# Moving the first level of a three-way bf16 split from GpSimd to ScalarE and VectorE, and a normalisation the other way

## The chip, the cores and the metric

The kernel runs on one core of one Trainium2 chip. The metric is device time in microseconds of one execution; the number compared is the median over several executions. The profile is that of one execution, taken by the hardware profiler; its span runs from the first to the last instruction.

## The reference

The input X has 16 batches of 256 tokens of 128 features. One attention layer with 16 heads of 8 features follows, its weights being inverse squared distances, then a quantised linear layer; each is added to its input and normalised.

```python
Xn = (X - mu) / sqrt(var + 1e-5)
P = Xn @ W_in.T + b_in                      # per head: Q, K, V, G of 8 features each
sq = q2 + k2.T - 2 * Q @ K.T                # q2, k2: sums of squares over a head
W = (1e-4 + sqrt(max(sq, 0))) ** -2
W = W / (1e-4 + sum(W))
x = layernorm(X + X + (G * (W @ V)) @ W_out.T + b_out)
lhs_scale = max(abs(x)) / 127 per row; rhs_scale = max(abs(rhs)) / 127 per column
x = layernorm(x + round(x / lhs_scale) @ round(rhs / rhs_scale) * lhs_scale * rhs_scale)
```

## The kernel before, in words

The work goes in NG = 8 steps of GB = 2 batches each. Step s computes the distances and weights of its own two batches, and beside that prepares the operands of step s + 1 and finishes rows of steps s - 1, s - 2 and s - 3. Every engine has its own queue, an order written out by hand in a function `step(s)`; the cases s = 0, s = 1 and s >= 2 are written separately, and a tail follows the last step. Engines meet by semaphores alone.

The distances of the reference are large differences of products, so Q, K and the sums q2 and k2 are each split into three bf16 numbers, whose sum is the fp32 value (LEVELS = 3). The path of one batch to its operands is this:

1. TensorE transposes the normalised rows into the PSUM tile `pm` (`x_transpose`, L728), ScalarE copies them to `xnT` (`evict_xT`, L324), TensorE projects q and k into `pm` (`project_qk`, L740).
2. ScalarE reads `pm` twice in `qk_evict` (L588): squares into `squares` (L594), a copy into the first 512 columns of the fp32 tile `rest` (L595).
3. TensorE sums the squares per head into `pm` (`head_sums`, L749), VectorE copies these into the last 256 columns of `rest` (`evict_head_sums`, L1007 to L1012).
4. GpSimd splits (`split`, L505 to L516): cast to bf16 (L510), subtract (L513), cast (L510), subtract and cast (L516), each over 128x768.
5. SyncE sends the parts to DRAM and fetches them back in the order of the operands `qop` and `kop` (`send` L369, `fetch` L383).
6. In the meantime TensorE projects v and the gates into `pm` (`project_vg`, L759), which VectorE (batches 2 to 7) or ScalarE evicts (`evict_vg`, L301). `pm` is one tile: the next batch's `x_transpose` waits until the gates of this one are evicted.

The split of the very first batch is VectorE's own (`split_first_batch`, L1014).

With the operands there, TensorE computes distances in 8 pairs of heads a batch (`distances`, L769) into two PSUM tiles in turn; VectorE clamps each pair into `wts` (`clamp`, L1022, L1031); ScalarE takes ln and then sigmoid of units of four pairs (L629, L634), which gives the root of a weight; each change between ln and sigmoid loads a table. GpSimd squares quarters of a batch in place (`square`, L488, L493); the last few squares are VectorE's (55, 57, 59, 61; L1102) and ScalarE's (62). TensorE applies the weights to the values (`weigh`, L790), VectorE evicts the sums (`evict_sums`, L313), TensorE turns them (`tokens_first`, L814), VectorE gates them (`gate`, L1034).

The rows of a step then go through the projection out (`project_out`, L831), statistics, normalisation, quantisation, `q_transpose`, `feed_forward`, a second sum and second statistics, nearly all on VectorE. The last normalisation of the output rows is ScalarE's four activations (`normalise_out`, L597 to L602), which need a bias: VectorE's reduction of means (L1073) times the inverse deviation, a product of four columns on GpSimd (`negative_bias`, L501 to L503). SyncE stores the rows from the single tile `z` (`store_out`, L424).

GpSimd's order in a step s >= 2 is: split, three squares, split, one square, the product, four squares. The first one to eight squares still belong to the step before.

Of the kernel before, what the change touches and what calls it, by code (L numbers as in the profile page):

```python
# [29 lines left out]
ALU = mybir.AluOpType  # L30
# [7 lines left out]
GB = 2  # L38
# [32 lines left out]
SPLIT_STEPS = 3  # L71
# [9 lines left out]
def attention_block(nc, X, W_in, b_in, W_out, b_out, rhs, out):  # L81
# [9 lines left out]
    with ctx:  # L91
# [145 lines left out]
        values_ok, vg_ev, split_ok = sem("values_ok"), sem("vg_ev"), sem("split_ok")  # L237
# [97 lines left out]
        def _(sp):  # L335
# [56 lines left out]
            def step(s):  # L392
# [7 lines left out]
                elif s == 1:  # L400
                    load_values(s - 1)
                    send(s * GB + 1, 1)
                    fetch(s * GB + 1, s * (GB * PAIRS), operand_moves(s * GB + 1, 1), op_in[1])
                    load_normalised(s + 1, 1)
                    send((s + 1) * GB, 0)
                    load_normalised(s + 2, 0)
                    fetch((s + 1) * GB, s * (GB * PAIRS) + PAIRS, operand_moves((s + 1) * GB, 0), op_in[0])
                    load_residual(s - 1)
                else:
                    if s >= 1:  # L410
                        load_normalised(s + 1, 1)
                    load_values(s - 1)
                    send(s * GB + 1, 1)
# [3 lines left out]
                    if s + 1 < NG:  # L417
                        send((s + 1) * GB, 0)
                        load_normalised(s + 2, 0)
                    load_residual(s - 1)  # L420
                    if s + 1 < NG:
                        fetch((s + 1) * GB, s * (GB * PAIRS) + PAIRS, operand_moves((s + 1) * GB, 0), op_in[0])
# [47 lines left out]
        def _(pool):  # L470
# [30 lines left out]
            def negative_bias(r, w):  # L501
                pool.wait_ge(inv_ok, r + 2)
                nc.gpsimd.tensor_tensor(w.nb, w.nu, w.rs[1], ALU.mult).then_inc(nb_ok, 1)  # L503

            def split(g):  # L505

                pool.wait_ge(sums_ok, g + 1)
                pool.wait_ge(parts_out, 16 * STORES * g)
                for l in range(LEVELS - 1):
                    nc.gpsimd.tensor_copy(parts[:, l, :], rest[:, :]).then_inc(split_step, 1)  # L510
                    pool.wait_ge(split_step, (g - 1) * SPLIT_STEPS + 2 * l + 1)
                    if l < LEVELS - 2:
                        nc.gpsimd.tensor_tensor(rest[:, :], rest[:, :], parts[:, l, :], ALU.subtract).then_inc(split_step, 1)  # L513
                        pool.wait_ge(split_step, (g - 1) * SPLIT_STEPS + 2 * l + 2)
# [3 lines left out]
            def step(s):  # L518
# [25 lines left out]
                else:  # L544
# [8 lines left out]
                    if s >= 3:  # L553
                        negative_bias(s - 3, F_MAIN[s % 2])
# [852 lines left out]
```

## Time and profile before

| What | Value |
|---|---|
| Median of three executions | 394.61 us (390.9 to 395.27) |
| The profiled execution | 393.13 us |
| Its span | 391.2 us |
| Mean granted TensorE clock | 0.891 |
| Busy: TensorE, VectorE, ScalarE, GpSimd | 299.2, 302.2, 316.8, 316.3 us |
| Longest lines of the chain that ended last | GpSimd squares L493 13%, VectorE clamps L1031 7%, operand loads 7%, weighing L808 6%, sigmoids L634 5% |

PE is TensorE's matmuls, PEld its weight loads, DVE is VectorE, ACT ScalarE, POOL GpSimd, and SPq SyncE's queue of DMAs. L12 is line 12 of the kernel. Of the busy share of an engine, only what lies in a stage where that engine ends last is time of the kernel; a share of 81% over the span may be 99% in one stage and 40% in another. `x15` is the number of instructions of a group.

### The profile page before, as it was taken

What the parts mean: (1) busy time and instruction counts of PE and PEld (TensorE: products, weight loads), DVE (VectorE), ACT (ScalarE), POOL (GpSimd) and SP (SyncE); (2) the same over time, 40 slices, a digit from 0 to 9 for tenths busy, and PEclk for the clock granted to TensorE, in tenths of its full rate; (3) what the DMA queues carried; (4) which work ended last, traced back from release to release, by engine and by line L of the source; (5) the groups of instructions that cost most, each with busy time, mean ns of one, the idle gap of its engine ahead of it and who ended that gap; (6) DMA issues with size and microseconds to landing.
All of it is one profiled execution on the core that took longest, in us unless ns stands there. A gap on an engine that the chain in (4) does not pass through costs nothing.

```text
span 391.2 us, 6014 instructions
## 1 busy us (share of the span) xinstructions
PE 299.2 (76%) x2216; PEld 159.2 (41%) x2216; DVE 302.2 (77%) x691; ACT 316.8 (81%) x234; POOL 316.3 (81%) x165
## 2 busy tenths in 40 slices
PE   1487989985987978988878877869798778639850
PEld 0133444443343544544434534444445344424430
DVE  6585567567586689968995799659958996896986
ACT  1322789999978898799999999998889999996603
POOL 5408999999897999789999999999889986493400
PEclk9999999999597997898999999987979958957965
DMA  7233567738551825065516651585146560000001
GB/s 208 74 113 95 165 204 228 206 84 191 129 138 54 223 89 152 3 189 162 151 39 178 177 147 39 160 186 143 52 137 148 149 163 2 27 28 0 10 19 54
DMA packets 35510, 46.13 MB, mean 118 GB/s; under 512 B 2719, under 2 KB 27555, under 8 KB 33104
## 3 DMA queue, kind: packets, MB, share of 16 engines
q1 hardware_dynamic: 34954, 45.50, 42.1%
q8 instruction: 17, 0.28, 0.3%
q10 hardware_dynamic: 528, 0.26, 0.2%
q14 instruction: 11, 0.09, 0.1%
HBM read 30.54 MB, written 15.20 MB: 117 GB/s over the span
## 4 chain that ended last, share of the span: by engine, by line
DVE 23%; PE 22%; POOL 21%; ACT 12%; DMA 9%; issue 8%; SPq 4%; ACTq 0%; DVEq 0%
POOL wts L493 13%; DVE wts L1031 7%; DMA kop<-parts 7%; PE av_ps L808 6%; ACT wts L634 5%; SPq L390 3%; PE sq_ps L785 3%; POOL rest L513 3%; POOL parts_sb L516 3%; POOL parts_sb L510 3%; PE pm L745 2%; ACT wts L629 2%; DMA sums<-parts_sb 2%; DVE y L1084 2%; PE fm L837 2%
## 5 line engine op out<-in xcount | busy, mean ns | idle before, releaser
L493 POOL TENSOR_TENSOR wts<-wts 128x2048 f32<-128x2048 f32 x59 | 211.7, 3614 | 17.8 <-ACT wts L634 17.8
L1031 DVE TENSOR_SCALAR wts<-sq_ps 128x1024 f32<-128x1024 f32 x128 | 150.9, 1213 | 31.0 <-PE sq_ps L785 30.5
L629 ACT ACTIVATE wts<-wts 128x4096 f32<-128x4096 f32 x32 | 114.8, 3612 | 8.5 <-DVE wts L1031 8.4
L634 ACT ACTIVATE wts<-wts 128x4096 f32<-128x4096 f32 x32 | 114.8, 3617 | 0.1
L785 PE MATMUL sq_ps<-qop,kop 78*128 78x256 bf16 x512 | 86.1, 314 | 25.9 <-DVE wts L1031 14.3
L808 PE MATMUL av_ps<-wts,vg 128*9 128x256 f32 x960 | 70.4, 444 | 4.3 <-DVE wts L1102 2.7
L785 PEld LDWEIGHTS sq_ps<-qop,kop 78*128 78x128 bf16 x512 | 49.3, 109 | 58.5 <-DVE wts L1031 25.1
L808 PEld LDWEIGHTS av_ps<-wts,vg 128*9 128x9 f32 x960 | 26.0, 101 | 39.3 <-issue 21.5
L510 POOL CAST parts_sb<-rest 128x768 bf16<-128x768 f32 x30 | 24.7, 825 | 21.1 <-DVE rest L1012 20.1
L299 DVE COPY avs<-av_ps 128x1024 f32<-128x1024 f32 x14 | 17.1, 1218 | 22.9 <-PE av_ps L808 22.9
L765 PE MATMUL pm<-w_vg,xnT 128*128 128x256 f32 x64 | 27.2, 515 | 3.1 <-DVE rest L1012 3.1
L745 PE MATMUL pm<-xnT,w_qk 128*128 128x256 f32 x64 | 27.9, 526 | 1.5 <-ACT xnT L296 1.5
L513 POOL TENSOR_TENSOR rest<-rest,parts_sb 128x768 f32<-128x768 f32 x15 | 24.7, 1647 | 1.2
L516 POOL TENSOR_TENSOR parts_sb<-rest,parts_sb 128x768 bf16<-128x768 f32 x15 | 24.7, 1645 | 1.2
L726 PE MATMUL av_ps<-ident,avs 128*128 128x128 f32 x120 | 18.6, 306 | 7.8 <-DVE avs L299 7.2
L726 PE MATMUL pm<-ident,xin 128*128 128x128 f32 x32 | 8.0, 341 | 15.8 <-ACT xin L578 7.6
L594 ACT ACTIVATE squares<-pm 128x512 f32<-128x512 f32 x16 | 9.4, 587 | 13.2 <-PE pm L746 13.2
L726 PEld LDWEIGHTS av_ps<-ident,avs 128*128 128x128 f32 x120 | 15.5, 158 | 10.6 <-DVE avs L299 9.6
L497 POOL TENSOR_SCALAR wts<-wts,mv,std 128x128 f32<-128x128 f32 x24 | 18.7, 800 | 0.0
L755 PE MATMUL pm<-squares,head_sel 128*16 128x256 f32 x64 | 12.4, 473 | 7.6 <-ACT rest L595 7.6
L296 ACT ACTIVATE vg_stage<-pm 128x128 f32<-128x128 f32 (+1 forms) x30 | 7.1, 310 | 10.4 <-PE pm L766 10.4
L765 PEld LDWEIGHTS pm<-w_vg,xnT 128*128 128x128 f32 x64 | 11.7, 229 | 9.4 <-DVE rest L1012 6.6
(166 smaller groups left out, 384.4 us busy)
## 6 DMA issues: line engine op xcount, KB each, us to landing
qop<-parts SPq DMA_DIRECT2D x15, 576.0 KB
kop<-parts SPq DMA_DIRECT2D x45, 192.0 KB
parts<-parts_sb SPq DMA_DIRECT2D x32, 192.0 KB, 2.3
vg<-vg_stage SPq DMA_DIRECT2D x16, 272.0 KB, 2.2
vg<-vg SPq DMA_DIRECT2D x8, 544.0 KB, 8.4
xres<-in_L_attn_X SPq DMA_DIRECT2D x8, 256.0 KB, 3.0
out<-z SPq DMA_DIRECT2D x7, 256.0 KB, 2.3
xin<-xn SPq DMA_DIRECT2D x12, 128.0 KB, 7.0
```

The costliest lines, as they stand in the source:

```text
L493: nc.gpsimd.tensor_tensor(a, a, a, ALU.mult).then_inc(w_pool, 1)
L510: nc.gpsimd.tensor_copy(parts[:, l, :], rest[:, :]).then_inc(split_step, 1)
L513: nc.gpsimd.tensor_tensor(rest[:, :], rest[:, :], parts[:, l, :], ALU.subtract).then_inc(split_step, 1)
L516: nc.gpsimd.tensor_tensor(parts[:, l + 1, :], rest[:, :], parts[:, l, :], ALU.subtract).then_inc(split_ok, 1)
L629: nc.scalar.activation(a, a, ACT.Ln, scale=LN_SCALE).then_inc(ln_ok, 1)
L634: nc.scalar.activation(a, a, ACT.Sigmoid, scale=-0.5, bias=SIG_BIAS).then_inc(sig_ok, 1)
L726: return nc.tensor.transpose(dst, src, idn)
L745: nc.tensor.matmul(a, w_qk[:, side, :], xnT[:, :], start=True, stop=False)
L765: nc.tensor.matmul(a, xnT[:, n * PART:(n + 1) * PART], wv, start=True, stop=False)
L785: last = nc.tensor.matmul(sq_ps[p % 2][:, c:c + T], kop[b][:, h * T + n * PART:h * T + (n + 1) * PART], qop[b][:, h * T:(h + 1) * T], star ...
L808: last = nc.tensor.matmul(w.av[32 * j:32 * j + VW, c, :], vg[u][:, b * TT + kt, h * VW:(h + 1) * VW], wts[u][:, at:at + T], start=(kt == 0 ...
L1031: nc.vector.tensor_scalar(wts[u][:, at:at + PAIR], sq_ps[p % 2][:, :], SQ_FLOOR, None, ALU.max).then_inc(sq_ok, 1)
```

## The change

- The first bf16 level is written by others. ScalarE's copy in `qk_evict` goes to `parts[:, 0]` (bf16) in place of `rest`, and waits for the stores of the previous split in place of that split. VectorE subtracts that level from `pm` into `rest` (`subtract_high`, new). For the head sums VectorE writes the first level and then the difference. GpSimd's `split` keeps two of four instructions. `split_first_batch` loses the same two.
- The last normalisation of the rows of steps 0 to 4 is GpSimd's (`normalise_out`, four tensor_scalar with mean and inverse deviation), in place of the product `negative_bias` there and ScalarE's four activations. VectorE's reduction L1073 goes.
- Most queues have another order.

```diff
             def split(g):
                 pool.wait_ge(sums_ok, g + 1)
+                pool.wait_ge(values_ok, g + 1)
                 pool.wait_ge(parts_out, 16 * STORES * g)
-                for l in range(LEVELS - 1):
-                    nc.gpsimd.tensor_copy(parts[:, l, :], rest[:, :]).then_inc(split_step, 1)
-                    pool.wait_ge(split_step, (g - 1) * SPLIT_STEPS + 2 * l + 1)
-                    if l < LEVELS - 2:
-                        nc.gpsimd.tensor_tensor(rest[:, :], rest[:, :], parts[:, l, :], ALU.subtract).then_inc(split_step, 1)
-                        pool.wait_ge(split_step, (g - 1) * SPLIT_STEPS + 2 * l + 2)
-                    else:
-                        nc.gpsimd.tensor_tensor(parts[:, l + 1, :], rest[:, :], parts[:, l, :], ALU.subtract).then_inc(split_ok, 1)
+                nc.gpsimd.tensor_copy(parts[:, 1, :], rest[:, :]).then_inc(split_step, 1)
+                pool.wait_ge(split_step, g * SPLIT_STEPS)
+                nc.gpsimd.tensor_tensor(parts[:, 2, :], rest[:, :], parts[:, 1, :], ALU.subtract).then_inc(split_ok, 1)
...
-            def negative_bias(r, w):
+            def normalise_out(r, w):
                 pool.wait_ge(inv_ok, r + 2)
-                nc.gpsimd.tensor_tensor(w.nb, w.nu, w.rs[1], ALU.mult).then_inc(nb_ok, 1)
+                for n in range(w.n):
+                    last = nc.gpsimd.tensor_scalar(w.z[:, n, :], w.z[:, n, :], w.mv[1][:, n, 0:1], w.rs[1][:, n:n + 1],
+                                                   ALU.subtract, ALU.mult)
+                last.then_inc(out_ok, 1)
...
                     square(8 * s - 1)
-                    if s >= 3:
-                        negative_bias(s - 3, F_MAIN[s % 2])
                     square(8 * s)
                     square(8 * s + 1)
+                    if s >= 3:
+                        normalise_out(s - 3, F_MAIN[s % 2])
                     square(8 * s + 2)
...
                 act.wait_ge(qk_mm, g + 1)
                 if not is_first(g):
-                    act.wait_ge(split_ok, g)
+                    act.wait_ge(parts_out, 16 * STORES * g)
                 nc.scalar.activation(squares[:, :, :], pm_qk, ACT.Square)
-                nc.scalar.activation(rest[:, 0:VALS], pm[:, 0:VALS], ACT.Copy).then_inc(values_ok, 1)
+                nc.scalar.activation(parts[:, 0, 0:VALS], pm[:, 0:VALS], ACT.Copy).then_inc(high_ok, 1)
...
+            def subtract_high(t, b):
+                g = t * GB + b
+                dve.wait_ge(high_ok, g + 1)
+                if not is_first(g):
+                    dve.wait_ge(split_ok, g)
+                nc.vector.tensor_tensor(rest[:, 0:VALS], pm[:, 0:VALS], parts[:, 0, 0:VALS], ALU.subtract).then_inc(values_ok, 1)
+
             def evict_head_sums(t, b):
                 g = t * GB + b
                 dve.wait_ge(sums_mm, g + 1)
-                if not is_first(g):
-                    dve.wait_ge(split_ok, g)
-                nc.vector.tensor_copy(rest[0:HEADSUM, VALS:VALS + T], pm[0:HEADSUM, 0:T]).then_inc(sums_ok, 1)
+                nc.vector.tensor_copy(parts[0:HEADSUM, 0, VALS:VALS + T], pm[0:HEADSUM, 0:T]).then_inc(high_sums, 1)
+                dve.wait_ge(high_sums, g + 1)
+                nc.vector.tensor_tensor(rest[0:HEADSUM, VALS:VALS + T], pm[0:HEADSUM, 0:T],
+                                        parts[0:HEADSUM, 0, VALS:VALS + T], ALU.subtract).then_inc(sums_ok, 1)
```

The new orders that the prediction speaks of, one engine's queue a line (in a step s >= 2 where nothing else is said; `p` marks work for step s + 1):

```
ScalarE  step 0: xT p0, qk p0, ln, xT p1, qk p1, ln, sigmoid, sigmoid    (was: xT, qk, ln, sigmoid, xT, ln, qk, sigmoid)
ScalarE  step 1: ln, xT p0, ln, qk p0, ln, sigmoid, xT p1, sigmoid, qk p1, sigmoid, ln, sigmoid
ScalarE  step:   ln, xT p0, ln, qk p0, ln, ln, vg p0, sigmoid, xT p1, sigmoid, qk p1, sigmoid, sigmoid, vg p1, deviations
         (was:   ln, ln, xT p0, ln, normalise_out, qk p0, ln, sigmoid, vg p0, xT p1, sigmoid, qk p1, sigmoid, sigmoid, vg p1, deviations)
VectorE  step:   clamps 0-1, inverses, normalise_sum, clamps 2-4, evict_sums, row_scales, clamps 5-6, subtract_high p0, clamp 7,
                 head sums p0, quantise, gate, clip, clamp 8, scale_product, clamp 9, second_sum, clamp 10, evict_sums, clamps 11-12,
                 statistics, evict_oT, variance, subtract_high p1, clamp 13, head sums p1, clamp 14, first_statistics, gate, variance, clamp 15
         (was:   the head sums p0 behind quantise, clip and gate; gate ahead of first_statistics)
TensorE  step:   the end is now ... distances 13-14, head_sums p1, project_out, tokens_first, project_vg p1, distance 15
SyncE    step:   load_residual, load_values, send p1, load xn, fetch p1, store_out, send p0, fetch p0, load xn
         (was:   load xn, load_values, send p1, fetch p1, store_out, send p0, load xn, load_residual, fetch p0)
Tail, VectorE:   square 55 inside step 7, ahead of its last two clamps; square 57 ahead of the inverses    (was: 55 at the end of step 7, 57 behind the inverses)
Tail, GpSimd:    squares 52, 53, 54, 56, normalise_out, 58    (was: 52, 53, 54, the product, 56, 58)
```

In VectorE's line clamps 0 to 7 are those of the first batch and 8 to 15 those of the second.

## Rows read from the trace of the kernel before

**Rows 1.** The page's busy line: us, share of the span, instructions of each engine.

```profile
PE 299.2 (76%) x2216; PEld 159.2 (41%) x2216; DVE 302.2 (77%) x691; ACT 316.8 (81%) x234; POOL 316.3 (81%) x165
```

**Rows 2.** Busy time by stretches: span, then each engine, granted clock, DMA share.

```profile
98.00:139.00 41.00, 36.77 (x271) 19.09 (x268) 26.56 (x38) 35.17 (x17) 37.16 (x18) 0.80 0.52 136
...
178.50:217.30 38.80, 31.67 (x277) 17.77 (x276) 33.06 (x70) 37.80 (x30) 38.35 (x18) 0.96 0.47 129
...
256.20:299.00 42.80, 36.23 (x283) 19.46 (x282) 33.27 (x71) 38.70 (x30) 39.70 (x20) 0.84 0.54 137
```

**Rows 3.** Timeline of GpSimd: start and duration in us, line, operation, shapes, count.

```profile
178.40 0.82 POOL L510 CAST parts_sb<-rest 128x768 bf16<-128x768 f32 x1
...
187.08 0.20 POOL L503 TENSOR_TENSOR small<-small 128x4 f32<-128x4 f32 x1
...
217.27 0.82 POOL L510 CAST parts_sb<-rest 128x768 bf16<-128x768 f32 x1
```

**Rows 4.** Groups by line and shape, GpSimd: busy us, mean ns, idle before.

```profile
L493 POOL TENSOR_TENSOR wts<-wts 128x2048 f32<-128x2048 f32 x59 | 211.7, 3614 | 17.8 <-ACT wts L634 17.8
...
L510 POOL CAST parts_sb<-rest 128x768 bf16<-128x768 f32 x30 | 24.7, 825 | 21.1 <-DVE rest L1012 20.1
L513 POOL TENSOR_TENSOR rest<-rest,parts_sb 128x768 f32<-128x768 f32 x15 | 24.7, 1647 | 1.2
...
L497 POOL TENSOR_SCALAR wts<-wts,mv,std 128x128 f32<-128x128 f32 x24 | 18.7, 800 | 0.0
```

**Rows 5.** ScalarE's timeline: two rows of step 0, each later step's first load.

```profile
41.57 0.60 ACT L594 ACTIVATE squares<-pm 128x512 f32<-128x512 f32 x1 [5.47 <-PE pm L746]
...
53.62 0.38 ACT L296 ACTIVATE xnT<-pm 128x256 f32<-128x256 f32 x1 [1.10 <-PE pm L726]
...
101.08 1.28 ACT L629 ACT_TABLE_LOAD   x1
...
142.09 1.28 ACT L629 ACT_TABLE_LOAD   x1
...
183.40 1.28 ACT L629 ACT_TABLE_LOAD   x1
...
222.28 1.28 ACT L629 ACT_TABLE_LOAD   x1
...
261.44 1.28 ACT L629 ACT_TABLE_LOAD   x1
...
303.64 1.28 ACT L629 ACT_TABLE_LOAD   x1
...
339.20 1.28 ACT L629 ACT_TABLE_LOAD   x1
```

**Rows 6.** Groups by line and shape, ScalarE: the activations of the output rows.

```profile
L600 ACT ACTIVATE z<-z,small 128x128 f32<-128x128 f32 x24 | 9.8, 480 | 0.5 <-POOL small L503 0.5
```

**Rows 7.** Groups by line and shape, VectorE: PSUM readers nearest to the new instructions.

```profile
L1012 DVE COPY rest<-pm 48x256 f32<-48x256 f32 x16 | 6.5, 409 | 6.8 <-PE pm L755 6.7
...
L1134 DVE TENSOR_TENSOR z<-fm,y 128x512 f32<-128x512 f32 x7 | 4.8, 687 | 0.2
```

**Rows 8.** Waits of VectorE, 178.5 to 217.3: us, times, longest.

```profile
DVE avs L299 <- PE av_ps L808: 4.0, 1, 4.0
DVE av_ps L1043 <- PE fm L839: 1.4, 1, 1.4
```

**Rows 9.** Timelines of SyncE and TensorE: a split's stores, distances that waited.

```profile
206.64 0.91 SPq L375 DMA_DIRECT2D parts<-parts_sb  x2
...
221.77 1.05 PE L785 MATMUL sq_ps<-qop,kop 78*128 78x256 bf16 x8 [1.88 <-DMA kop<-parts]
```

**Rows 10.** Timelines of GpSimd and VectorE at the tail.

```profile
342.44 2.16 POOL L503 TENSOR_TENSOR small<-small 128x4 f32<-128x4 f32 x1 [5.31 <-DVE small L1075]
...
342.28 2.26 DVE L1102 TENSOR_TENSOR wts<-wts 128x2048 f32<-128x2048 f32 x1
```

**Rows 11.** Waits over the whole span: VectorE's copy of the head sums.

```profile
DVE rest L1012 <- PE pm L755: 6.7, 4, 3.3
```

More of the change, by code:

```diff
@@ L928, in step @@
                     project_out(s - 2, part_1)
-                    distances(s, 1, 6, 8)
+                    tokens_first(s - 1, 0, A_MAIN[0])
                     if p:
                         project_vg(s + 1, 1)
+                    distances(s, 1, 7, 8)
             pe.wait_ge(ident_ok, 5)
@@ L1177, in step @@
                         m2 = normalise_sum(part_2)
-                    clamps(s, 0, 1, 2)
-                    if s >= 1 and 2 * s + 1 in VECTOR_VG:
-                        evict_vg(dve, by_vector, s, 1)
+                    clamps(s, 0, 2, 5)
+                    evict_sums(dve, by_vector, s - 2, 1, A_MAIN[1])
                     if f:
@@ L1183, in step @@
                         m2 = row_scales(part_2)
-                    clamps(s, 0, 2, 4)
+                    clamps(s, 0, 5, 7)
+                    if p:
+                        subtract_high(s + 1, 0)
+                    clamps(s, 0, 7, 8)
+                    if p:
+                        evict_head_sums(s + 1, 0)
                     if f:
@@ L1203, in step @@
                         m2 = statistics(part_2, 1)
-                    clamps(s, 1, 1, 2)
-                    if p and 2 * s + 2 in VECTOR_VG:
-                        evict_vg(dve, by_vector, s + 1, 0)
-                    clamps(s, 1, 2, 3)
-                    evict_sums(dve, by_vector, s - 1, 0, A_MAIN[0])
                     evict_oT(dve, by_vector, s - 2, part_1)
@@ L1212, in step @@
                         variance(part_2, 1, second_var)
-                    clamps(s, 1, 3, 6)
+                    if p:
+                        subtract_high(s + 1, 1)
+                    clamps(s, 1, 5, 6)
+                    if s == NG - 1:
+                        square(55)
                     if p:
                         evict_head_sums(s + 1, 1)
+                    clamps(s, 1, 6, 7)
+                    m1 = first_statistics(s - 2, part_1)
                     gate(s - 1, 0, A_MAIN[0])
-                    m1 = first_statistics(s - 2, part_1)
-                    clamps(s, 1, 6, 7)
                     after(m1)
@@ L1271, in _ @@
             dve.wait_ge(chain, input_statistics(lambda i: x_all[:, i, :], GT, EARLY))
+            subtract_high(0, 0)
             evict_head_sums(0, 0)
@@ L1286, in _ @@
             input_variance(GT, NB * TT)
+            subtract_high(0, 1)
             evict_head_sums(0, 1)
@@ L1332, in _ @@
             after(m_b)
+            m_b = normalise_sum(F_MAIN[0])
+            after(m_b)
+            m_b = row_scales(F_MAIN[0])
+            m_c = inverse(F_LAST[0], 0, 3)
+            after(m_b)
             quantise(NG - 2, F_MAIN[0])
-            gate(NG - 1, 1, A_LAST[1])
-            m_c = inverse(F_LAST[0], 0, 3)
-            clip(NG - 2, F_MAIN[0])
             after(m_c)
             m_c = normalise_sum(F_LAST[0])
+            gate(NG - 1, 1, A_LAST[1])
             after(m_c)
             m_c = row_scales(F_LAST[0])
+            clip(NG - 2, F_MAIN[0])
             after(m_c)
```

219 lines of the change are left out of this document (108 added, 111 removed).

## The prediction

> **What bounds the kernel now.** I read the busy line of the page first, then the chain of waits, then the busy time by stretches, then the timelines of GpSimd and ScalarE, and last the waits inside one steady step. The busy line shows no single limit: ScalarE 316.8, GpSimd 316.3, VectorE 302.2, TensorE 299.2 us of 391.2 [rows 1]. The stretches tell more. In the steady step from 178.5 to 217.3 GpSimd is busy for 38.35 of 38.80 us and ScalarE for 37.80, VectorE for only 33.06 [rows 2]. The GpSimd timeline confirms it: the second split of a step starts at 178.40 and again at 217.27, 38.87 us apart, and no row between them has idle time in front [rows 3]. That time is eight squares of 3.6 us (3.56 from start to start, as GpSimd's instructions overlap a little), two splits of 5.1 and a small product [rows 4]. So GpSimd ends last in the two steps from 178 to 256, with ScalarE less than 1 us behind. The other steps are longer for other reasons. ScalarE's first table load of a step stands at 101.08, 142.09, 183.40, 222.28, 261.44, 303.64 and 339.20 [rows 5]: 41.0, 41.3, 38.9, 39.2, 42.2 and 35.6 us. In the 41.0 one ScalarE idles 5.8 of 41.0 us, and TensorE's granted clock is 0.80 there, 0.84 in the stretch with the 42.2 one, 0.96 in the steady one [rows 2].
>
> **GpSimd, per step.** A split is four instructions: two casts of 825 ns, a subtraction of 1647 and a last one of the same shape. One cast and one subtraction leave: 0.82 + 1.65 + 0.1 of gaps, 2.55 of 5.1 us, so 5.1 a step. What comes is the last normalisation, four 128x128 tensor_scalar. The same form and shape runs 24 times in normalise_ahead on GpSimd, 18.7 us in all [rows 4], so 3.1 us for four in place of a product of 0.2 [rows 3]. A step becomes 38.9 - 5.1 + 3.1 - 0.2 = 36.7 us.
>
> **ScalarE, per step.** The four activations of the output rows leave, 1.6 us a step (9.8 us for 24) [rows 6]. The qk copy stays one instruction and only changes its output to the bf16 level. A step's work becomes 37.8 - 1.6 = 36.2. In steps 0 and 1 two pairs of ln and sigmoid are joined, which takes off two table loads of 1.28 [rows 5].
>
> **VectorE, per step.** Twice it gets subtract_high and one more head-sum instruction. No row has a bf16 second operand from SBUF, so I bound subtract_high by the nearest rows: 687 ns for a subtraction-like tensor_tensor of PSUM and SBUF, 128x512, and 409 for the small 48x256 copy out of PSUM [rows 7]. I take 0.69, since the shape and the PSUM operand are the same; below, 0.41 would be 0.6 us less per step. The second head-sum instruction is put at 0.42. That is 2 x (0.69 + 0.42) = 2.2 (the small reduction that goes I leave out), so 33.06 becomes 35.3 us busy. In the same steady step VectorE waits 4.0 us before evicting the weighed sums and 1.4 for the output projection [rows 8]; what is left of 38.80, some 0.3, are gaps in its own chains. The 4.0 hangs on TensorE, which stood at x_transpose until ScalarE had evicted vg behind a sigmoid. The new order puts that eviction ahead of the table load and the sigmoid, one load (1.28) and one sigmoid earlier, and puts more VectorE work ahead of evict_sums, so I cost the wait at nothing; if that cover is gone it is 4.0. The 1.4 stays (first_statistics now meets it in place of gate). I add 0.6 for the last clamp of a step, which now stands behind tokens_first and project_vg on TensorE. Path: 35.3 + 0.3 + 1.4 + 0.6 = 37.6. So VectorE becomes the bound, about 1 us above GpSimd's 36.7, and ScalarE waits for clamps.
>
> **The new waits.** ScalarE's qk copy now waits until the stores of the previous split have landed, not just until the split is done. Today the split's stores are issued at 206.64 and all operands are there at 221.77, 15.1 us later [rows 9]. The stores are the first part of that way, before the operands' issue, so less than half of it; ScalarE reaches the first batch's copy half a step after them and the second batch's about as soon as they land. I cost the wait at nothing, with 2 us a step above; queued behind it are the remaining sigmoids, and GpSimd's squares behind these. VectorE's subtract_high waits for ScalarE's copy; behind it in VectorE's queue stand clamps, for which TensorE's distances and ScalarE's ln wait. GpSimd's normalisation waits for inverses of VectorE's next step, as the product does today; behind it stand two squares. On SyncE load_residual moves to the front of a step: it waits for a projection of the step before, and the values' load and a send are queued behind it; the operands' fetch moves ahead of two loads and is issued some 1 us sooner. I cost both at nothing, with up to 1 us either way.
>
> **Head.** Step 0's second qk copy moves ahead of the second ln. Today ScalarE copies qk of the first batch at 41.57 and gets to the next transposed x at 53.62 [rows 5]: that chain of 12 us (head sums, values, their eviction, transpose) is covered by an ln and a sigmoid, and now only by an ln. Adding a projection and a copy to it, the second ln starts some 2 to 3 us later than today, and both sigmoids and the pooled squares come behind it. I expect ScalarE to be 4 us late at the start of step 1, the saved loads already taken off. Of that the 5.8 us of idle time in 98 to 139 [rows 2] absorb most, as the qk copies of step 1 are earlier than today. At the start of step 3 I put +1, with bounds of -2 and +4.
>
> **Sum.** Head +1.0. Step 3: 41.3 to 37.6, -3.7. Step 4: -1.3. Step 5: -1.6. Step 6 ran at a low clock with TensorE busy 36.2 of 42.8 us [rows 2], so I let it fall only to 39.5: -2.7. Step 7 has no next step to prepare: -1.0. Tail: today GpSimd stands 5.3 us before the product at 342.44, and squares 56 and 58 run only behind it [rows 10]; 56 now comes ahead of the normalisation, so the squares end 2.6 us sooner at best; I take -1.0. Together -10.3, the span 391.2 becomes 380.9. The profiled execution took 393.13, 1.93 more than its span, so 382.8. The median of the three runs shown is 394.61, 1.5 above the profiled one, so I round up to 383.
>
> **A rule that speaks against the tail.** The tail's product of four elements takes 2.16 us where the one at 187.08 takes 0.20 [rows 3], and it began at 342.44 inside a VectorE square that ran from 342.28 to 344.54 [rows 10]. The Trainium skill, SBUF — State Buffer, section SBUF: two separate sides, says that VectorE instructions with two SBUF inputs and GpSimd share one port pair, held for a whole instruction, and that whoever comes second waits. By that rule the trace agrees where GpSimd came second; no row shows VectorE coming second. Today squares 55 and 57 ran while GpSimd stood idle; square 55 now lies in step 7 beside pooled squares, and 57 ahead of the inverses. If VectorE waits out a pooled square for each, that is up to 2 x 3.6 = 7.2 us, in place of the 1.0 gained.
>
> **Rivals.**
> 1. VectorE's waits are hidden altogether, and GpSimd sets the step at 36.7. For it: 35.3 us of work is below 36.7. Against it: VectorE's queue is in order, and every clamp, the clip, the gate and the statistics wait for TensorE. Steps 3 to 7 then give -4.6, -2.2, -2.5, -4.5, -1.5, head 0, tail -2.6: -17.9, so 375.
> 2. VectorE's squares stand behind pooled ones at the tail. For it: the 2.16 us row. Against it: only one direction is shown. Two waits of about 2.5 in place of the 1.0 gain: 383 + 6 = 389. With one wait only, 386.
> 3. TensorE and the operands' loads hold the steps. For it: 0.80 to 0.84 granted clock in two of the long steps, 15 us from store to operand, and pooled squares that come later in step 1. Against it: TensorE is idle 7 of 38.8 us at 0.96. Then head +4, step 3 -3.7, steps 4 and 5 -1.3 and -1.6, step 6 and tail 0, step 7 -1: -3.6, so 389.5, about no change.
> 4. Slower: VectorE is held in subtract_high. It waits w for ScalarE's copy, twice a step, with all clamps queued behind it. VectorE has waited up to 3.3 us for the head sums on this same path [rows 11]. Ten such waits in steps 2 to 6 eat the 10.3 us gained at w = 1.0; from there on the kernel is slower. At w = 2, twice that break-even, it is +9.7: 403. Against it: the new order puts two clamps or more between the copy and the subtraction.
>
> **How the numbers follow.** Forecast 0.42, its own range 378 to 387; rival 1 0.17; rival 2 0.11; rival 3 0.16; rival 4 0.14. A measurement of this kernel can tell about 1% from no change, that is 3.9 us. Faster by over 1% (below 390.7) are the forecast, rivals 1 and 2 (together 0.70) and some of rival 3 (0.05): 0.75. Within 1% lies most of the rest of rival 3 and the weak end of rival 4: 0.13. Slower: 0.12. The range runs from 373 (rival 1 with the subtraction at 0.41) to 394 (rival 3 with its head late by 4 more), and leaves out rival 4 and the outer end of rival 1.
>
> **What would show it.** Right: splits on GpSimd of two instructions, 2.5 us; a steady step between ScalarE's first loads of 37 to 38 us; GpSimd with idle time ahead of its squares; the 4.0 us wait before the eviction of sums gone; VectorE with the smallest idle time; the first load of step 3 between 140 and 146. Wrong: steady steps of 39 us or more with waits of 1 us or more before subtract_high (rival 4), or before the distances on operands (rival 3); a GpSimd step without idle time at 36.7 (rival 1); a VectorE square in the tail that lasts over 3 us (rival 2).

## The result and the profile after

The changed kernel takes 414.56 us (median of 4 runs, 413.22 to 419.48) beside 394.94 for the kernel before in the same comparison: a ratio of 1.0521, interval 1.0464 to 1.0578. It is 5.2% slower, where 383.0 was predicted. Here and below, executions more than 1.5% above the fastest of the same kernel are left out of the ratios, but not of medians and ranges. Its profiled execution took 413.22 us with a span of 411.4, 20.2 us above the span of before. The busy line of after answers to [rows 1]:

```profile
PE 319.7 (78%) x2216; PEld 170.7 (41%) x2216; DVE 320.8 (78%) x716; ACT 307.0 (75%) x212; POOL 294.6 (72%) x150
```

GpSimd and ScalarE lost work as meant (21.7 and 9.8 us). VectorE got 18.6 us more in 25 more instructions. TensorE runs the same 2216 matmuls and is busy 20.5 us longer; its mean granted clock over the span went from 0.891 to 0.845. The busy time by stretches shows where. These are steps 3 to 6 of after, between ScalarE's first table loads (as in [rows 5]); the columns are those of [rows 2]:

```profile
145.39:187.89 42.50, 35.30 (x280) 20.25 (x280) 36.80 (x77) 36.58 (x25) 37.27 (x14) 0.88 0.49 134
187.89:229.30 41.41, 34.81 (x277) 20.26 (x276) 35.30 (x74) 36.36 (x26) 36.69 (x17) 0.88 0.46 125
229.30:276.89 47.59, 41.49 (x277) 21.89 (x276) 35.57 (x74) 36.81 (x25) 38.94 (x18) 0.71 0.40 111
276.89:321.27 44.38, 37.54 (x277) 21.20 (x276) 35.39 (x74) 36.47 (x25) 36.58 (x17) 0.81 0.39 118
```

Before, these four steps were 41.3, 38.9, 39.2 and 42.2 us [rows 5]; together they grew by 14.3. The rest: 3.3 us at the start of step 3, 2.2 in step 7 (37.8 instead of 35.6), 0.4 in the tail; the sum is the 20.2. VectorE, ScalarE and GpSimd have nearly the work that was predicted for them (35.3, 36.2, 36.7; VectorE's 36.80 in step 3 and GpSimd's 38.94 in step 5 are the furthest off), and room beside it. Only TensorE's busy time goes with the length of the step, and that with the clock: 41.49 us at 0.71, 34.81 at 0.88, where [rows 2] have 31.67 at 0.96, for nearly the same number of matmuls. Steps 2 to 6 of after as one stretch (the row of before stands with the experiments):

```profile
108.75:321.27 212.52, 180.44 (x1352) 100.43 (x1344) 169.75 (x341) 181.25 (x118) 177.82 (x74) 0.83 0.44 123
```

TensorE is idle there for 32.1 us and was for 34.0 before, so the sum of its pauses did not grow. Its busy time did, by 11.9 us from 168.6, at a mean clock of 0.83 instead of 0.91.

The single instructions have the predicted sizes too. Groups by line and shape, after; VectorE's two new ones and the copy of the head sums, now a cast, then GpSimd's split and normalisation:

```profile
L1007 DVE TENSOR_TENSOR rest<-pm,parts_sb 128x512 f32<-128x512 f32 x16 | 10.9, 680 | 6.4 <-ACT parts_sb L593 6.4
...
L1014 DVE TENSOR_TENSOR rest<-pm,parts_sb 48x256 f32<-48x256 f32 x16 | 6.7, 417 | 0.5
...
L1012 DVE CAST parts_sb<-pm 48x256 bf16<-48x256 f32 x16 | 6.6, 414 | 7.6 <-PE pm L750 7.6
...
L512 POOL CAST parts_sb<-rest 128x768 bf16<-128x768 f32 x15 | 12.4, 824 | 35.3 <-DVE rest L1014 35.3
...
L503 POOL TENSOR_SCALAR z<-z,small 128x128 f32<-128x128 f32 x20 | 15.7, 794 | 3.9 <-DVE small L1075 3.9
```

So the price is not in the size of an instruction. What has changed is who waits for it. TensorE's waits over the whole span, before,

```profile
PE sq_ps L785 <- DVE wts L1031: 14.3, 22, 1.3
PE sq_ps L785 <- DMA kop<-parts: 11.5, 6, 3.8
...
PE pm L755 <- ACT rest L595: 7.6, 6, 2.9
```

and after:

```profile
PE sq_ps L780 <- DVE wts L1032: 27.4, 33, 2.6
PE pm L750 <- DVE rest L1007: 14.0, 11, 2.0
...
PE sq_ps L780 <- DMA kop<-parts: 3.9, 2, 2.7
```

TensorE waits less for operands (11.5 to 3.9 us). That need not be the shorter split: run i5 below leaves the whole split to GpSimd and has 4.5. The waits for VectorE's clamps doubled (14.3 to 27.4). They come with the new orders: the run with the orders alone (e1 below) has 23.7, the one with the split alone (e3) 13.2. The third wait is the new one. The head sums (the line with `pm` on the left) are written over q and k in the same PSUM tile, so they can't start until q and k have been read. Before, that was ScalarE's copy. Now it is ScalarE's copy and, behind it, VectorE's subtraction. One such hand-over, in the timeline of step 4 of after (start, duration):

```profile
214.65 1.35 PE L780 MATMUL sq_ps<-qop,kop 78*128 78x256 bf16 x8
...
215.25 0.86 DVE L1057 BATCH_NORM_STATS2 small<-z 128x6 f32<-128x128 f32 x4
215.25 0.59 ACT L593 ACTIVATE parts_sb<-pm 128x512 bf16<-128x512 f32 x1
...
216.02 0.67 DVE L299 COPY o<-fm 128x512 f32<-128x512 f32 x1
216.61 0.37 DVE L1062 BATCH_NORM_AGGREGATE small<-small 128x2 f32<-128x6 f32 x4
216.90 0.66 DVE L1007 TENSOR_TENSOR rest<-pm,parts_sb 128x512 f32<-128x512 f32 x1
...
217.61 0.61 PE L750 MATMUL pm<-squares,head_sel 128*16 128x256 f32 x4 [1.62 <-DVE rest L1007]
```

ScalarE's copy ends at 215.84, and TensorE has nothing else from about 216.0. VectorE first does three things that stand ahead in its queue, then 0.66 us of subtraction, and TensorE goes on at 217.61. What follows is seen in stretches of 2 us (the last column but two is the granted clock):

```profile
214.00:216.00 2.00, 1.87 (x11) 0.81 (x10) 2.00 (x6) 1.25 (x3) 2.00 (x1) 1.00 0.62 160
216.00:218.00 2.00, 0.39 (x4) 0.12 (x4) 2.00 (x8) 2.00 (x1) 2.00 (x2) 1.00 0.48 130
218.00:220.00 2.00, 2.00 (x13) 1.48 (x9) 1.97 (x4) 2.00 (x2) 2.00 (x1) 0.76 0.12 30
220.00:222.00 2.00, 2.00 (x8) 1.50 (x8) 0.59 (x1) 2.00 (x1) 1.92 (x3) 0.50 0.00 0
222.00:224.00 2.00, 2.00 (x10) 1.66 (x10) 0.89 (x4) 0.85 (x1) 2.00 (x2) 0.50 0.00 0
```

TensorE stands for 1.6 us, its clock then falls to its lower level (0.50 of full speed, 1.2 GHz), and the projections and transposes behind the pause run at half speed with TensorE busy all the time. Half clock behind a pause shows nowhere as a wait. The stretches show that the one followed the other, not that the pause was the reason. In the steady step of before TensorE's head sums waited as long, and its clock stayed at 1.00:

```profile
198.15 0.61 PE L755 MATMUL pm<-squares,head_sel 128*16 128x256 f32 x4 [1.74 <-ACT rest L595]
```

```profile
198.00:200.00 2.00, 1.85 (x17) 1.27 (x18) 1.93 (x8) 2.00 (x2) 2.00 (x1) 1.00 0.42 131
200.00:202.00 2.00, 1.89 (x10) 0.94 (x9) 1.97 (x5) 1.98 (x2) 2.00 (x2) 1.00 0.00 0
```

### The profile page after: what moved, and what is told of

Same layout as the page of the kernel before. It is cut to its first block, busy times and chain, and to the rows that moved or that the text cites. A ratio compares the mean times of both kernels' runs of the same rounds, so it can differ in the third digit from the quotient of the medians.

```text
span 411.4 us, 6002 instructions
## 1 busy us (share of the span) xinstructions
PE 319.7 (78%) x2216; PEld 170.7 (41%) x2216; DVE 320.8 (78%) x716; ACT 307.0 (75%) x212; POOL 294.6 (72%) x150
## 4 chain that ended last, share of the span: by engine, by line
PE 46%; DVE 34%; DMA 5%; issue 5%; ACT 4%; POOL 2%; SPq 2%; ACTq 0%; DVEq 0%; POOLq 0%
PE av_ps L803 13%; DVE wts L1032 12%; PE sq_ps L780 8%; PE pm L760 5%; DMA kop<-parts 4%; PE av_ps L721 4%; DVE avs L299 4%; PE fm L832 3%; PE pm L750 3%; PE pm L740 2%; PE fm L833 2%; PE pm L721 2%; POOL wts L492 2%; PE pm L761 2%; DVE rest L1007 2%
## 5 line engine op out<-in xcount | busy, mean ns | idle before, releaser
L492 POOL TENSOR_TENSOR wts<-wts 128x2048 f32<-128x2048 f32 x59 | 213.9, 3652 | 46.6 <-ACT wts L632 46.6
L780 PE MATMUL sq_ps<-qop,kop 78*128 78x256 bf16 x512 | 89.3, 315 | 32.3 <-DVE wts L1032 27.4
L803 PEld LDWEIGHTS av_ps<-wts,vg 128*9 128x9 f32 x960 | 26.7, 103 | 38.0 <-issue 22.5
L512 POOL CAST parts_sb<-rest 128x768 bf16<-128x768 f32 x15 | 12.4, 824 | 35.3 <-DVE rest L1014 35.3
L760 PE MATMUL pm<-w_vg,xnT 128*128 128x256 f32 x64 | 29.6, 556 | 2.4 <-DVE rest L1014 2.3
L299 DVE COPY avs<-av_ps 128x1024 f32<-128x1024 f32 x14 | 17.1, 1220 | 14.6 <-PE av_ps L803 14.6
L740 PE MATMUL pm<-xnT,w_qk 128*128 128x256 f32 x64 | 26.1, 496 | 1.0 <-ACT xnT L296 1.0
L721 PE MATMUL av_ps<-ident,avs 128*128 128x128 f32 x120 | 24.5, 372 | 1.9 <-DVE avs L299 1.4
L750 PE MATMUL pm<-squares,head_sel 128*16 128x256 f32 x64 | 14.5, 546 | 14.0 <-DVE rest L1007 14.0
L721 PEld LDWEIGHTS av_ps<-ident,avs 128*128 128x128 f32 x120 | 20.1, 193 | 4.3 <-DVE avs L299 1.9
L832 PE MATMUL fm<-xres,ident 128*128 128x128 f32 x56 | 18.7, 429 | 0.8 <-DVE o L299 0.8
L503 POOL TENSOR_SCALAR z<-z,small 128x128 f32<-128x128 f32 x20 | 15.7, 794 | 3.9 <-DVE small L1075 3.9
```

Of the source, the lines that this page charges most:

```text
L299: return nc.vector.tensor_copy(dst, src)
L492: nc.gpsimd.tensor_tensor(a, a, a, ALU.mult).then_inc(w_pool, 1)
L721: return nc.tensor.transpose(dst, src, idn)
L740: nc.tensor.matmul(a, w_qk[:, side, :], xnT[:, :], start=True, stop=False)
L750: last = nc.tensor.matmul(pm[32 * side:32 * side + H, 0:T], head_sel[:, side, :], squares[:, side, :], start=True, stop=True)
L760: nc.tensor.matmul(a, xnT[:, n * PART:(n + 1) * PART], wv, start=True, stop=False)
```

## The experiments

Each ratio is to the kernel before, measured together with that run (393.6 to 394.9 us); "steps 2 to 6" is the stretch between ScalarE's first table loads of step 2 and of step 7.

**Which part of the change: the orders or the moved work?** First the new orders of all queues with the functions of before (split and normalisation unmoved), the orders of before with the split alone moved, and these with the normalisation moved too.

```
# e1_orders_only: functions of before, every step(s) as in the changed kernel
# e3_split_only: before's step(s), with
+ subtract_high(s + 1, b)   # on VectorE, one clamp ahead of evict_head_sums
# e2_functions_only: e3, and GpSimd's normalise_out(s - 3) where negative_bias stood
```

> The new orders of all queues with the old functions: GpSimd splits with four instructions, ScalarE copies fp32 into rest and normalises the output rows, VectorE touches the head sums once. Theory O (the new orders are at fault: TensorE ends a step with projection out, transposes and the values' projection in one piece, and ScalarE and VectorE wait behind it): 405 to 412 us, steps of 41 us or more, ScalarE's wait for the values' projection of 4 us still there. Theory M (the moved work is at fault: TensorE's head sums now wait for VectorE, TensorE pauses there and its granted clock falls): 392 to 398, like the kernel before, and no low clock after the head sums of the second batch.

> The old orders of all queues, with only the split's first level moved: subtract_high stands about one clamp, or one gate, ahead of the head sums' eviction; the output rows stay ScalarE's. Theory O: 384 to 391, faster than before, as GpSimd is relieved by 5 us a step. Theory M: 403 to 412, with TensorE waiting for VectorE's subtraction ahead of the head sums in every step.

> As the run with the split alone, and the last normalisation of the rows of steps 0 to 4 moved to GpSimd too, at the old place of its small product. Both theories hold this move for harmless where GpSimd has time to spare: within 3 us of the run with the split alone. If GpSimd's wait for VectorE's inverses matters, it is slower than that run by 3 us or more.

Measured: orders alone 403.72 (ratio 1.0281, 1.0229 to 1.0333); split alone 411.1 (1.0468, 1.0422 to 1.0514); both functions 408.41 (1.0392, 1.0326 to 1.0458). The orders came out between the two theories: in that run the first load of step 2 stood at 107.6 us, 6.5 late, step 7 took 39.6 us instead of 35.6, and steps 2 to 6 took 198.7, 4 less than before. The moved split alone costs 17 us, as theory M had it; the normalisation costs nothing on top of it. The parts do not add up: 10 for the orders and 17 for the split, where the whole change costs 20. Steps 2 to 6 as one stretch, before,

```profile
101.08:303.64 202.56, 168.57 (x1383) 92.66 (x1382) 161.50 (x330) 185.70 (x131) 192.20 (x86) 0.91 0.47 128
```

and with the split alone moved:

```profile
103.82:322.45 218.63, 191.05 (x1386) 102.75 (x1385) 173.82 (x351) 185.51 (x130) 170.06 (x65) 0.79 0.45 121
```

The stretch is 16.1 us longer. TensorE is busy 22.5 us longer with the same matmuls and idle 6.4 us less; the clock went from 0.91 to 0.79. Its waits in the head sums, over the whole span, are the largest of all its waits:

```profile
PE pm L751 <- DVE rest L1008: 22.2, 16, 2.7
```

**Which property of the moved split: VectorE's work or the hand-over?** Two edits of the kernel with the split alone moved: the subtraction over 32 of 512 columns (the rest of the remainder left out), and the hand-over removed.

```
# f1_short_subtract
- tensor_tensor(rest[:, 0:VALS], pm[:, 0:VALS], parts[:, 0, 0:VALS], subtract)
+ tensor_tensor(rest[:, 0:32], pm[:, 0:32], parts[:, 0, 0:32], subtract)
# f2_no_handover: ScalarE also copies pm to rest in fp32; VectorE: rest -= parts[:, 0]
- pe.wait_ge(values_ok, g + 1)
+ pe.wait_ge(high_ok, g + 1)
```

> The kernel before with the split alone moved (411.1 us, 17 us over before), in which VectorE's subtraction of the high part takes only 32 of the 512 columns; the rest of the first level's remainder is left out and stays zero. The wait of TensorE's head sums for VectorE stays, the subtraction's work (0.68 us, twice a step) nearly goes. Theory H (the hand-over: TensorE stands until VectorE comes to the subtraction in its order, and its clock falls behind that pause): 406 to 411 us, TensorE's wait in the head sums still over 12 us of the span (22 in the run with the split moved). Theory W (work: VectorE is the bound, and each microsecond put on it is a microsecond of the step): 2 x 0.5 x 7 = 7 us less, 401 to 405 us.

> The kernel before with the split alone moved, without the hand-over: ScalarE copies q and k twice, in fp32 to the remainder and in bf16 to the high part, VectorE subtracts in place in SBUF, and TensorE's head sums wait for ScalarE's second copy alone. VectorE's work stays (the subtraction 0.68 us twice a step, from SBUF now), ScalarE gets some 0.6 us more, twice a step. Theory H: most of the 17 us come back, 395 to 402 us, and TensorE's wait in the head sums for VectorE is gone. Theory W: no gain, 409 to 416 us.

Measured: 397.13 (1.0076, 1.004 to 1.0112) and 405.65 (1.0295, 1.0253 to 1.0336). The first is below both theories' numbers: 0.5 us off each of 16 subtractions (0.686 to 0.186, 8 us) gave 14, though TensorE's waits for them still came to 16.2 us, from 22.2. The second lies between the theories and was no clean test, since the subtraction from SBUF took longer:

```profile
L1009 DVE TENSOR_TENSOR rest<-rest,parts_sb 128x512 f32<-128x512 f32 x16 | 20.4, 1276 | 12.1 <-ACT parts_sb L592 12.1
```

Even so, with 0.6 us more on VectorE each time and a copy more on ScalarE, it was 5 us faster. So I took the two properties apart in the kernel before, which computes all that it did; what is added is read by nobody.

```
# i1_vector_work: at the place of subtract_high, no wait; and behind evict_head_sums
+ tensor_reduce(junk_a, ident_4x128, add)        # 128x512
+ tensor_reduce(junk_b, ident_2x128, add)        # 128x256
# i2_hand_over: head_sums wait for `seen` in place of values_ok
+ dve.wait_ge(values_ok, g + 1)
+ tensor_copy(junk[:, 0:1], pm[:, 0:1]).then_inc(seen, 1)
# k1_sums_back: e4 below, VectorE only copies the head sums, GpSimd splits them
```

> The kernel before, computing all that it computed, with two extra VectorE instructions for each half of a step whose results nobody reads: a reduction of 128x512 (682 ns by a like one in the profile of before) where the run with the split alone moved has its subtraction, and one of 128x256 (about 0.4 us) behind the copy of the head sums. That is VectorE's added work of the change, 2 x 1.1 us a step, without the hand-over: TensorE's head sums wait for ScalarE alone, GpSimd does the whole split. Theory W (VectorE's work by itself lengthens the step): 407 to 414 us, near the 411.1 of the split moved. Theory H (the hand-over in the head sums does): 394 to 400 us.

> The kernel before, computing all that it computed, with the hand-over alone: TensorE's head sums wait for a copy of one column by VectorE, which stands where the run with the split alone moved has its subtraction and waits for ScalarE's copy as that one did. VectorE's work grows by some 0.1 us each time. Theory H: 404 to 411 us. Theory W: 394 to 398 us.

> The kernel after with tokens_first ahead of the distances (404.5 us), in which the head sums' first level goes back to GpSimd (from group 1 on): VectorE loses a 48x256 operation of 0.42 us twice a step, GpSimd gets two of 48x256. Theory W by the run with the short subtraction (0.5 us off VectorE twice a step gave 14 us): 393 to 399 us. Theory H: the hand-over is as before, 402 to 407 us, less than 2 us for VectorE's part.

Measured: work alone 397.4 (1.0096, 1.005 to 1.0142), hand-over alone 397.67 (1.0104, 1.0064 to 1.0144). Theories W and H both fall as single causes: 4 us each, where the moved split costs 17. Run k1 takes 0.42 us of VectorE's work twice a step out of e4, a version of the changed kernel that is described further down. It gave 6.5 us by the medians (397.99 beside 404.5) and 8.5 by the ratios (1.0073, 1.0025 to 1.0122, beside 1.0289), as theory W had it. The subtraction is still inside the hand-over there (10.6 us of TensorE's waits, 10.3 in e4). But the work taken out stood between the head sums and the next projection on the same PSUM tile. So the last three runs ask where the work has to stand.

```
# i3_both: the 128x512 reduction inside the hand-over, the 128x256 one behind the copy
+ dve.wait_ge(values_ok, g + 1)
+ tensor_reduce(junk_a, ident_4x128, add).then_inc(seen, 1)
# i4_behind: the same work, but TensorE waits only for a copy of one column ahead of it
+ tensor_copy(seen_col, pm[:, 0:1]).then_inc(seen, 1)
+ tensor_reduce(junk_a, ident_4x128, add)
# i5_inside: i3 without the 128x256 reduction
```

> The kernel before, computing all that it computed and with the whole split on GpSimd, with hand-over and work together: a 128x512 reduction (676 ns) that nobody reads stands where the run with the split alone moved has its subtraction, waits for ScalarE's copy as that one does, and TensorE's head sums wait for it; one of 128x256 (0.40 us) stands behind the copy of the head sums. The two alone gave +3.8 and +4.0 us. Theory I (work and hand-over are worth more together than apart, and that is where the 17 us of the moved split are): 405 to 413 us. Theory A (they add, and what is left of the 17 us comes from elsewhere in the moved split, from GpSimd's or ScalarE's new waits): 400 to 404 us.

> As the run before it, but the head sums wait only for a copy of one column by VectorE, and the 128x512 reduction stands right behind that copy: the same waits, nearly the same work, only not between ScalarE's copy and TensorE's head sums. If the price is that the work lies inside the hand-over: 400 to 404 us. If VectorE's load and the hand-over are enough wherever the work stands: the same as the run before it within 2 us.

> As the first of the three, with the 128x512 reduction inside the hand-over and without the 128x256 one. If the price is that the work lies inside the hand-over: within 2 us of the first. If VectorE's work counts by its sum: 2 x 0.4 x 7 = 5.6 us less than the first, or more.

Measured: inside with both (i3) 408.51, with 403.22 to 414.13 in four executions too spread for a verdict; behind (i4) 399.01 (1.0105, 1.007 to 1.014); inside without the small one (i5) 407.9 (1.033, 1.0273 to 1.0388). The pair i5 and i4 settles where the work may not stand, in the orders of before. Work and hand-over together cost 13 us when the 0.68 us lie between ScalarE's copy and TensorE's head sums. The same instruction one place later, behind the signal, costs 9 us less. What the 0.4 us that nobody waits for cost can't be told from i3, whose executions lie on both sides of i5's. Steps 2 to 6 with the work inside (i5),

```profile
104.86:317.00 212.14, 183.30 (x1384) 99.03 (x1384) 168.97 (x341) 185.52 (x130) 194.88 (x86) 0.83 0.47 123
```

and behind (i4):

```profile
103.73:308.74 205.01, 171.38 (x1384) 94.05 (x1384) 172.40 (x361) 185.84 (x130) 193.24 (x87) 0.89 0.47 126
```

VectorE does more in the faster one; TensorE does the same matmuls in 11.9 us less. And the waits alone wouldn't tell them apart. In the slower one the head sums wait longer,

```profile
PE pm L757 <- DVE junk L1012: 23.8, 16, 3.1
...
PE sq_ps L787 <- DMA kop<-parts: 4.5, 3, 3.1
```

in the faster one the operands do:

```profile
PE sq_ps L788 <- DMA kop<-parts: 14.5, 7, 4.7
PE pm L758 <- DVE seen_col L1013: 14.1, 15, 2.1
```

The sums are 28.3 and 28.6 us, in 19 and 22 waits. What differs in these two profiles is the clock, 0.83 and 0.89 in the mean. Over all executions that does not hold so plainly: one of i4 with 397.30 us and one of i5 with 405.53 had the same mean clock over the span, 0.861. So the place of the work is shown to cost the 9 us; that it does so through the clock is not shown.

**Is it the pause?** In the changed kernel three edits touch the pause ahead of the head sums.

```
# e4_tokens_ahead: on TensorE
+ tokens_first(s - 1, 0, ...)      # ahead of distances(s, 1, 5, 7), not behind project_out
# f4_filled_pause: e4, and project_out ahead of head_sums(s + 1, 1)
# h1_fill_after (on the changed kernel), h2_fill_before (on the kernel before):
- distances(s, 0, 6, 8)            # steps 2 to 6; h1: and distances(s, 1, 5, 7), h2: and distances(s, 1, 5, 6)
+ distances(s, 0, 6, 8, again=2)   # the last pair three times into the same place
```

> The changed kernel with one edit in TensorE's queue: the transposes of the weighed sums stand ahead of distances 13 and 14, as they did before, not behind the projection out at the end of the step. Theory O: the 1 to 2 us of transposes leave the serial end of each step, 404 to 410 us. Theory M: 412 to 416, no change, as the pause ahead of the head sums stays.

> The kernel after with tokens_first ahead of the distances (404.5 us), with project_out ahead of the second head sums on TensorE, so that useful work stands in the pause in which the head sums wait for VectorE. Theory P (the pause itself and the lower clock behind it cost the time): 398 to 402 us, mean granted clock over 0.86. Rival (the pause only moves, TensorE waits for the next thing that VectorE is late with): 403 to 407 us, clock near 0.85.

> The kernel after, in which the last pair of distances ahead of each head sums of steps 2 to 6 is computed three times instead of once, into the same place: 1 us more of TensorE's work at full clock, at the place where it stands up to 2.0 us for VectorE's subtraction (14.0 us of such waits in the span). 
> The kernel before with the same two extra passes over the last pair of distances ahead of the head sums of steps 2 to 6, where TensorE waits less there (7.6 us in 6 waits for ScalarE's copy). It is the price of the filling by itself: 10 x 1 us of work at full clock, half of it beside waits: 396 to 401 us by theory V. By theory C it is 386 to 396, if one of the seven stretches at low clock (49 us in all) goes with it.

Measured: 404.5 (1.0289, 1.024 to 1.0339), 412.23 (1.0463, 1.0428 to 1.0498), 409.35 (1.0392, 1.0336 to 1.0448) and 396.86 (1.0045, 1.0004 to 1.0086). Computing the pair of distances ahead of each head sums three times took 5 us off the changed kernel (its ratio was 1.0521, and the intervals don't meet), though TensorE got some 10 us more to do; its wait in the head sums fell from 14.0 to

```profile
PE pm L750 <- DVE rest L1008: 8.1, 7, 2.0
```

and the 1 us pieces with a clock under 0.75, between the start of step 2 and the tail, from 91 to 84 (counted from a table of such stretches). The time is what theory C expected, but the step in low clock is smaller than to the 70 expected, so that the pause alone is not shown to carry the loss. In the kernel before, where little waits there, the same filling brought nothing. With tokens_first ahead (e4), 10 of the 20 us came back, as theory O had it and theory M did not, with the wait at 10.3 and the clock of steps 2 to 6 at 0.87 instead of 0.83. With project_out ahead as well it went wrong: the wait fell to 7.2, but project_vg now waited 7.5 us for VectorE's head sums, and the clock fell to 0.82. Theory P misses there, and so does its rival's 403 to 407, though a pause did open in the next place. Which order TensorE needs is not settled by these runs.

**The orders by step.** Steps 0 and 1 of e4 in the order of before; then the functions of before with the new orders only in steps 2 to 6; then that with tokens_first ahead.

```
# f3_old_start: e4, branches s == 0 and s == 1 of every engine from before
# g_mid: kernel before, with a branch 1 < s < NG - 1 from e1
# g_mid_tokens: g_mid with tokens_first as in e4
```

> The kernel after with tokens_first ahead of the distances (404.5 us), with steps 0 and 1 of all engines in the order of before. Theory O (the new orders of steps 0 and 1 cost 5 to 7 us in the head, whatever the split does): 397 to 401 us, the first logarithm of step 1 ends the head near 102 to 104 us and not 108. Rival (the head is late because of the split itself, the orders don't matter there): 403 to 407 us, head near 108.

> The functions of before, with the new orders only in steps 2 to 6; steps 0, 1, 7 and the tail stay as before. Theory O (the new orders lose in the head and in the last step, 6.5 and 4.0 us in the run with the orders alone, and gain 4 us in steps 2 to 6): 388 to 393 us. Rival (the gain in the middle was only step 2, which began late in that run): 394 to 398 us.

> As the run before it (before's functions, new orders only in steps 2 to 6), with tokens_first ahead of the distances before the second head sums, the edit that took 10 us off the kernel after. If that edit helps by what it does to TensorE's order whatever the split is: 384 to 390 us. If it only made room for VectorE's subtraction: the same as the run before it within 2 us.

Measured: 406.0 (398.25 to 407.12), 396.52 (1.0033, 0.9996 to 1.0069) and 396.93 (1.0049, 1.0012 to 1.0085). f3 has no verdict: three of its four executions took 405.25 to 407.12 us and one 398.25, so that each expectation has runs on its side. In the profile of one of the long ones (406.76) the head ends at 103.7 us as expected, 4.5 sooner than in e4. In g_mid the orders of steps 2 to 6 neither gain nor lose, so most of the 10 us of the orders alone (403.72 beside 393.95) lies in the head and in step 7. tokens_first ahead gains nothing there, as expected if in the changed kernel it only made room for VectorE's subtraction. No version of these runs beat the kernel before.

## Why the prediction was wrong

**GpSimd, ScalarE per step.** Right: 36.7 and 36.2 predicted, 36.69 and 36.36 measured in step 4.

**VectorE per step.** The work was right to the last digit (35.3), and in step 4 the wait of 4.0 us did go (0.9 measured); over the whole span these waits fell only from 22.9 to 14.6 us. The path was put at 37.6 and came out at 41.4: first_statistics met 2.5 us instead of 1.4, and further waits for the gate (1.0), the clamps (0.7) and the head sums (0.5) stood in that step. All are waits for TensorE, which was slower.

**The new waits.** This is the step that failed. It named VectorE's wait for ScalarE's copy, the stores and SyncE, and put all into the sum at nothing. It left out the one that counts: TensorE's head sums, which waited for ScalarE, now wait for VectorE. A 0.69 us instruction was priced on VectorE's path, where it costs little (4 us in i1), and not on TensorE's, where i5 shows 13 us in all for what lies in the hand-over. Of e3's 17 us about 4 are left. The second head-sum instruction, which lies in the next hand-over of the same tile, may be some of it: it was worth 6.5 us or more in k1, but in other orders. Apart from k1 this was measured in the orders of before. How much of the changed kernel's 20 us the hand-over is, beside its new orders (10 us by themselves in e1, 10 us back in e4), no run separates.

**TensorE's clock.** Rival 3 had the lower clock in it and came to 389.5; it let no step grow. Busy time that grows at half clock was in no term of the sum: 11.9 us more in steps 2 to 6 for no more matmuls, of which no run shows what sets it off. The rival's other half, the operands' loads, went the other way (11.5 to 3.9 us).

**Rival 4** had the sign, not the mechanism. VectorE waited for ScalarE's copy only 0.2 us between 108.75 and 359; TensorE waited for VectorE.

**Head and step 7.** Put at +1.0 (bounds -2 to +4) at the start of step 3: 3.3 measured, inside the bounds. At the start of step 1 ScalarE was expected 4 us late and was 4.3 (first load at 69.10 instead of 64.85). But step 1 added 3.4 to that, for which the sum had no term. Step 2 then took 4.4 off (36.6 us), as it was to absorb most of the delay. ScalarE's timeline of step 0 after, beside 41.57 and 53.62 [rows 5]:

```profile
46.45 3.62 ACT L627 ACTIVATE wts<-wts 128x4096 f32<-128x4096 f32 x1 [0.59 <-DVE wts L1032]
52.55 0.38 ACT L296 ACTIVATE xnT<-pm 128x256 f32<-128x256 f32 x1 [2.49 <-PE pm L721]
56.05 0.60 ACT L592 ACTIVATE squares<-pm 128x512 f32<-128x512 f32 x1 [3.12 <-PE pm L741]
...
57.02 3.62 ACT L627 ACTIVATE wts<-wts 128x4096 f32<-128x4096 f32 x1
...
61.95 7.13 ACT L632 ACTIVATE wts<-wts 128x4096 f32<-128x4096 f32 x2
```

Both sigmoids now end at 69.08, where before the first ended at 52.52 and GpSimd's first square stood at 56.17; now it stands at 67.29. Step 7 was put at -1.0 and came out at +2.2. Square 55 stands in it now, and rival 2's row is there; timelines of VectorE and GpSimd:

```profile
350.28 4.67 DVE L1102 TENSOR_TENSOR wts<-wts 128x2048 f32<-128x2048 f32 x1
```

```profile
342.08 16.32 POOL L492 TENSOR_TENSOR wts<-wts 128x2048 f32<-128x2048 f32 x4 [8.15 <-ACT wts L632]
```

The square took 4.67 us where its like took 2.26 [rows 10]. GpSimd's third square starts at 349.19 and ends at about 352.8, so VectorE's starts inside it, and the 2.4 us that it takes too long are about the rest of that square. GpSimd's fourth starts at 352.75 and takes 5.65 us, not 3.6 [rows 4]: it starts inside VectorE's, which ends at 354.95. By the rule of the Trainium skill, SBUF — State Buffer, section SBUF: two separate sides, whoever comes second at the shared port pair waits. The trace agrees, now also with VectorE second, which no row before showed. It was one square and not two, as the other three of VectorE's took 2.26 to 2.28 us.

**The sum.** Steps 3 to 6 were put at -9.3 and came out at +14.3; that is the whole miss but for the head (+2.3 against its term), step 7 (+3.2) and the tail (+1.4).

## What to carry to other kernels

When an instruction moves to another engine, list who waits for its result, and price it on the waiting engine's path: here the same 0.68 us instruction ahead of a signal cost 9 us more over the kernel than right behind it. A busy share doesn't show this: VectorE had more work in the faster of the two kernels. Where TensorE's busy time grows with the same matmuls, read its clock by stretches, since the waits view doesn't show that time; and test what you take for the reason of a low clock, as a pause of the same length can stand in a stretch at full clock.

## What the runs showed of the hardware

- Subtracting 128x512 on VectorE took 0.68 us from PSUM and SBUF in all 16 places (0.657 to 0.692). With both operands in SBUF (f2), where GpSimd works from SBUF too, it took 0.682 to 2.496 us, mean 1.276.
- TensorE's clock: a pause of 1.6 us in a full step after was followed by about 7 us at or near 0.50 with TensorE busy throughout; one of 1.7 us in a full step before was followed by 1.00. A lower clock need not cost time in proportion: g_mid ran its steps 2 to 6 at 0.84 (before: 0.91) in 205.8 us (before: 202.6), with TensorE's idle time smaller by 7.4 us.
